# The last quad's negated row maxima as a product of 48 rows in PSUM, and the stacks of the last two quads issued last

## Chip, cores and metric

The kernel runs on 8 cores of one Trainium2 chip. Each pair of cores handles one batch row, and each core of the pair takes half of its query tokens (512). The metric is the device time of one execution in microseconds, that of the slowest core. Lower is better.

## The reference, cut to what matters

```python
# x: (4, 1024, 256), 16 heads of 16 features
qkv = x @ w_qkv.T + b_qkv                       # split into q, k, v by head
scores = einsum('bhqd,bhkd->bhqk', q * 0.25, k) + mask   # block-sparse: own block, and block 0
attn = softmax(scores)                          # subtracts the maximum of each row
x = layernorm(x + (attn @ v).reshape(B, L, D) @ w_out.T + b_out)
x = layernorm(x + moe(x))                       # top 8 of 64 experts, 2 shared experts
```

A query sees the keys of its own block of 128 tokens and those of block 0. The tokens of block 0 see all keys. The softmax needs the maximum of each row ahead of the exponential.

## The kernel before, in words

**Precision.** Each f32 matrix is held as a high and a low f16 part, and a product is a sum of products of parts.

**Stacks.** The 16 heads are four quads (`q` = 0 to 3) of two pairs (`c` = 0, 1). For the scores, the high and low parts of 32 features are stacked over 96 of the 128 partitions of `ks` (keys) and `qz` (queries), so that one product gives all of a pair's terms. The projections leave the parts in other partitions, so the stacks are filled by transfers inside SBUF, in four groups: group 0 is quad 0, pair 0; group 1 is quad 0, pair 1; group 2 is quad 1 (both pairs); group 3 is quads 2 and 3 (both pairs). A group has three transfers of keys and three of queries: 64 KB each in groups 0 and 1, 128 KB each in group 2, 256 KB each in group 3. SyncE (SP) issues the keys of group 0 and all the queries (`stack_keys`, L339; `stack_queries`, L348). GpSimd (POOL) issues the keys of groups 1, 2 and 3, then the load of FFN weight group 1 (`load_group`, L400, 1 MB from HBM), and then splits weight group after weight group into parts (L433 to L439). The load of weight group 0 is issued earlier, at about 12 us. SP and POOL have a DMA queue each.

**Maxima.** Per quad there are 12 blocks of maxima (`maxima`, L964 and L968, on TensorE; a reduction on VectorE, L652, in `maximum`), and then `rows` (L976, L978): three transposes by the identity that put the maxima, 16 of them (4 heads by 4 tiles of queries) for 128 columns each, into a bank of PSUM. VectorE (`max_rows`, L660 to L665) reduces them further and writes the negated maxima as two f16 rows of parts, `mrh` and `mrl` (16 partitions by 128). For each quad SP waits for these and then transfers both to rows 96 and 97 of the query stack `qz` (L373, 4 KB each, semaphore `s_row`). The key stack has a constant there, so the score product subtracts the maximum by itself.

**Scores.** A quad has six steps (`n` from 0 to 23, so steps 18 to 23 are the last quad's). `scores(n)` (L1011) issues the products of a step, each with a stationary operand of 128 key columns and a moving operand of 512, 128 or 64 queries, into two banks; the first step of a quad waits for `s_row[q]`. ScalarE takes the exponential of two banks at once (L493), and `sum_values` (L1022) multiplies by the values. A finished quad is copied by ScalarE (L501), transposed back (L985) and normalized by VectorE (L676, L678). `features` (L994) transposes a pair of quads.

**Order.** The order of blocks is computed by the lists at the top of the kernel (`ring_entries`, `ring_step`). The 24 blocks of maxima of quads 0 and 1 come before step 0, and some 11 blocks follow per six steps; `rows` of a quad comes after the second block of the next quad. So the rows of quad 0 are formed after two blocks of quad 1, and block 24 (the first of quad 2) is issued after step 0. The rows of the last quad are formed after step 15, and steps 16 and 17 follow ahead of step 18. The blocks of quad `q` wait for its stack group (`maxima`). PE, ACT and DVE go through their instructions in order.

**After attention** come the output projection, layer norm, router and the FFN (L881), in which TensorE is nearly always busy.

Of the kernel before, what the change touches and what calls it, by code (L numbers as in the profile page):

```python
# [7 lines left out]
TB = 128  # L8
# [3 lines left out]
def post_ln_block_kernel(  # L12
# [27 lines left out]
    f32, f16 = mybir.dt.float32, mybir.dt.float16  # L40
    ALU = mybir.AluOpType
    ACT = mybir.ActivationFunctionType
# [105 lines left out]
    def score_bank(n, e):  # L148
        return SCORE_PAIRS[score_pair[n]] + e

    ctx = ExitStack()
    with ctx:
        def sb(name, shape, dt=f32):
            return ctx.enter_context(nc.sbuf_tensor(name, shape, dt))

        def sem(name):
            return ctx.enter_context(nc.semaphore(name))
# [18 lines left out]
        ks = sb("ks", [128, NQ, 2, L], f16)  # L176
        qz = sb("qz", [128, NQ, 2, 2, Q], f16)
        hm = sb("hm", [128, 2])
        cwt = sb("cwt", [128, Q], f16)[:, :]
        ident_sw = sb("ident_sw", [128, 128], f16)[:, :]  # L180
        vs = sb("vs", [128, NB, NH, HD + 1])
# [60 lines left out]
        s_x = [sem(f"x_loaded{n}") for n in range(2)]  # L242
        s_small = sem("small_inputs_loaded")
        s_hm = sem("head_masks_set")
        s_isw = sem("scaled_identity_ready")
        s_raw = [sem(f"ffn_weights_loaded{r}") for r in range(2)]
        s_pool = sem("pool_setup_steps")
# [5 lines left out]
        s_high, s_low = sem("input_high_parts"), sem("input_low_parts")  # L253
        s_prj, s_vals = sem("projected"), sem("values_projected")
        s_qkh, s_qkl, s_v = sem("qk_high"), sem("qk_low"), sem("values_ready")
        STACK_LOADS = [6, 3, 3, 3]
        POOL_LOADS = [0, 3, 3, 3]
        s_stk = [sem(f"stacks_loaded{n}") for n in range(len(STACK_GROUPS))]
        s_key = [sem(f"keys_loaded{n}") for n in range(len(STACK_GROUPS))]
        s_row = [sem(f"max_rows_loaded{q}") for q in range(NQ)]  # L260
# [80 lines left out]
        def stack_queries(engine, group, signal):  # L341

            _, pairs = STACK_GROUPS[group]
            done = 3 * pairs[-1] + 2
            for part, places, ready in ((qmh, (0, 1), s_qkh), (qml, (2,), s_qkl)):
                engine.wait_ge(ready, evicted[done])
                for to, rows, quads, pair in stack_rows(group, places):
                    engine.dma_start(qz[to, quads, pair, :, :], part[rows, pair, :, :]).then_inc(signal, 16)  # L348

        @block.sync  # L350
        def _(sp):
            for step, (is_weight, n) in enumerate(INPUT_SPLITS):
                if is_weight:
                    sp.dma_start(wa[:, :, W_COLS[n]], w_attn[:, :, W_COLS[n]]).then_inc(s_w[n], 16)
                else:
                    sp.dma_start(xk[:, :, X_HALF[n]], x_keys[:, :, X_HALF[n]]).then_inc(s_x[n], 16)
                if step == 1:
                    sp.wait_ge(s_bzero, 1)
                    for j in range(2):
                        sp.dma_start(braw[64 * j:64 * j + 2, :], bias_rows).then_inc(s_blo, 16)  # L360
            sp.dma_start(rwraw, router_w).then_inc(s_small, 16)
            sp.dma_start(b2raw, b2).then_inc(s_small, 16)
            sp.dma_start(bcol[:, :], hidden_bias).then_inc(s_small, 16)

            sp.wait_ge(s_pool, 2)
            stack_keys(sp, 0, s_stk[0])
            for group in range(len(STACK_GROUPS)):
                stack_queries(sp, group, s_stk[group])

            for q in range(NQ):  # L370
                sp.wait_ge(s_free, ring_index("rows", q) + 1)
                for j, part in enumerate((mrh, mrl[:, :])):
                    sp.dma_start(qz[KROWS + j:KROWS + j + 1, q, :, :, :], part).then_inc(s_row[q], 16)  # L373


            sp.wait_ge(s_gt32, 1)
            sp.dma_start(gate_rows, gate_t).then_inc(s_grow, 16)
            sp.wait_ge(s_grow, 16)
            sp.wait_ge(s_st, NSTEPS)
            for n in range(PE_GATES // 4, NR // 4):  # L380
                if n - PE_GATES // 4 == 4:
                    for g in range(POOL_GROUPS + 2, NG):
                        sp.wait_ge(s_wlow, NP * (g - POOL_GROUPS - 1))
                        sp.dma_start(graw[g % 2][:, :], w_ffn[g, :, :]).then_inc(s_late[g % 2], 16)
                if n - PE_GATES // 4 >= 4:
                    sp.wait_ge(s_hc, 4 * (n - 4) + 4)
                for a in range(2):
                    rows = gate_rows[8 * n + a:8 * n + 8:2, :]
                    sp.dma_start(spread[n % 4][HALF * a:HALF * a + HALF, :, :],
                                 rows.unsqueeze(0).to_broadcast([HALF, 4, Q])).then_inc(s_spread[n % 4], 16)  # L390

            for t in range(NT):
                sp.wait_ge(s_n2[t // 2], t % 2 + 1)
                sp.dma_start(out[:, t, :], y[:, t, :]).then_inc(s_out, 16)
            sp.wait_ge(s_out, NT * 16)

        @block.gpsimd
        def _(pool):
            def load_group(g):
                pool.dma_start(graw[g % 2][:, :], w_ffn[g, :, :]).then_inc(s_raw[g % 2], 16)  # L400
# [17 lines left out]
            pool.wait_ge(s_blo, 2 * 16)  # L418
            split_bias(slice(0, B_OUT), 0)
            pool.wait_ge(s_x[1], 16)  # L420
            load_group(0)
            split_bias(slice(B_OUT, BW), 1)
            pool.memset(ident[:, :], 0.0).then_inc(s_pool, 1)
            pool.wait_ge(s_pool, 3)
# [17 lines left out]
                    load_group(g + 2)  # L442

            pool.wait_ge(s_pool, 4)
            for group in range(1, len(STACK_GROUPS)):
                stack_keys(pool, group, s_key[group])
            load_group(1)
            for g in range(POOL_GROUPS):
                split_group(g)

# [1 line left out]
        def _(act):  # L452
# [28 lines left out]
                values(n)  # L481
            act.wait_ge(s_pool, 4)
            act.activation(ident_sw, ident[:, :], ACT.Copy, scale=SW).then_inc(s_isw, 1)

            for n in range(NSTEPS):
                q, s = n // STEPS, n % STEPS
# [106 lines left out]
        def _(dve):  # L593
# [3 lines left out]
            for row in range(0, 128, 32):  # L597
                for e in range(2):
                    dve.memset(hm[row:row + 32, e:e + 1], SQ / (SX * SW) * (row // 32 % 2 == e)).then_inc(s_hm, 1)
            dve.memset(gx[:, :, :, :], -3.0e38).then_inc(s_gx, 1)  # L600
            for j, value in enumerate((EPS * (SX * SW)**2, EPS)):
                dve.memset(eps[:, j:j + 1], value).then_inc(s_init, 1)
            dve.memset(vs[:, :, :, :].rearrange("p t h d -> p (t h) d")[:, :, HD:HD + 1], 1.0).then_inc(s_init, 1)
# [33 lines left out]
                if n in (2, 3):  # L637
                    input_low(n + 2)
            small_halves()
            dve.wait_ge(s_gx, 1)  # L640

            def maximum(q, m, r):

# [10 lines left out]
            def max_rows(q, r):  # L654

                src = ps[0:16, ring_bank[r], 2 * TB:3 * TB]
                dve.wait_ge(s_ring, r + 1)
                if q >= 1:
                    dve.wait_ge(s_row[q - 1], 2 * 16)
                dve.reduce_max(src[:, 0:HALF], ps[0:16, ring_bank[r], 0:3 * HALF].rearrange("p (k n) -> p n k", k=3),  # L660
                               axis=AX.X).then_inc(s_fix, 1)
                dve.wait_ge(s_fix, q + 1)
                dve.tensor_scalar(mrh, src, -1.0 / SROW, None, ALU.mult).then_inc(s_mrh, 1)
                dve.wait_ge(s_mrh, q + 1)
                dve.scalar_tensor_tensor(mrl[:, :], src, -1.0 / SROW, mrh, ALU.mult, ALU.subtract)\  # L665
                    .then_inc(s_free, 1)

            def normalize(q, r):
                o = ps[:, ring_bank[r], :].rearrange("p (t g d) -> p t g d", t=NT, g=4)
                dve.wait_ge(s_ring, r + 1)  # L670
                if q == 0:
                    for n in range(len(STACK_GROUPS)):
                        if POOL_LOADS[n]:
                            dve.wait_ge(s_key[n], 16 * POOL_LOADS[n])
                    dve.wait_ge(s_stk[0], 16 * STACK_LOADS[0])
                dve.reciprocal(rc[q % 2][:, :, :], o[:, :, :, HD]).then_inc(s_rc, 1)  # L676
                dve.wait_ge(s_rc, q + 1)
                dve.tensor_tensor(att[:, :, 64 * q:64 * q + 64].rearrange("p t (g d) -> p t g d", g=4),  # L678
                                  o[:, :, :, 0:HD], rc[q % 2][:, :, :].unsqueeze(3).to_broadcast([128, NT, 4, HD]),
                                  ALU.mult).then_inc(s_free, 1)  # L680
# [189 lines left out]
        def _(pe):  # L870
# [127 lines left out]
            def scores(n):  # L998
                q, s = n // STEPS, n % STEPS
                u, c = s // 2, s % 2  # L1000
                if s == 0:
                    pe.wait_ge(s_row[q], 2 * 16)
                if score_before[n]:
                    pe.wait_ge(s_exp, score_before[n])
                elif n < 2:
                    pe.wait_ge(s_v, 3 + n)
                else:
                    pe.wait_ge(s_free, LAST_ROWS + 1)
                for i, dst, src, w in SCORE_PRODUCTS[u]:
                    for e in range(2):  # L1010
                        last = pe.matmul(ps[:, score_bank(n, e), dst:dst + w], ks[:, q, c, TB * i:TB * i + TB],  # L1011
                                         qz[:, q, c, e, src:src + w], start=True, stop=True)
                last.then_inc(s_st, 1)

            def sum_values(unit):
# [287 lines left out]
```

## Time and profile before

| | us |
|---|---|
| median of 3 runs | 213.65 (212.29 to 213.69) |
| the profiled execution's own time | 211.48 |
| its span on the slowest core (core 5) | 209.7 |
| spans of the eight cores | 205.4 to 209.7 |

The profiled execution is 2.17 below the median of the runs. Its span runs from the first to the last instruction of core 5; 1.8 us lie around it. Rows are of core 5 where nothing else is said. In rows of a timeline the columns are start, duration, engine, line, operation, output and input; "xN" merges N instructions, and the bracket has the idle time before them and what ended it.

### The profile page before, as it was taken

Reading aid. Unit: us, or ns where it says so; the run is one execution under the profiler, and the core shown is the slowest. Engines: PE = TensorE matmul, PEld = TensorE weight load, DVE = VectorE, ACT = ScalarE, POOL = GpSimd, SP = SyncE. Lnnn points to the kernel's source line nnn. Section 1 sums busy time; section 2 is a strip of 40 time slices with the busy share of each in tenths; the row PEclk is TensorE's granted clock in tenths of the full one; section 3 lists DMA queues with packets and bytes.
Section 4 is the critical chain, followed back from the end, with each engine's and each line's share of the span. In section 5 each row is a group of like instructions: output and inputs, shape, how many; then the busy total and the mean of one; then the engine's idle time right before and its main releaser. Section 6 shows DMA issues by size and latency. Waiting matters only on the chain.

```text
span 209.7 us, 4151 instructions; the slowest of 8 cores (205.4 to 209.7 us)
## 1 busy us (share of the span) xinstructions
PE 177.5 (85%) x1684; PEld 118.3 (56%) x1684; DVE 121.1 (58%) x252; ACT 107.2 (51%) x165; POOL 79.2 (38%) x103
## 2 busy tenths in 40 slices
PE   0379955197998948998999999999999999999990
PEld 0025643073555534677767666666666666666680
DVE  5234876089879430166675327769778644444474
ACT  3245511006564825656995446766667544444452
POOL 8982699399999999940000000000000000000000
PEclk9999999679999996999999999999999999999999
DMA  5863499990605050504000399994763600000002
GB/s 146 174 229 135 105 183 213 213 254 4 206 0 205 0 206 2 202 17 186 3 0 0 47 227 210 210 232 131 248 131 71 129 0 3 0 0 3 0 0 100
DMA packets 9002, 23.21 MB, mean 111 GB/s; under 512 B 1348, under 2 KB 3140, under 8 KB 7704
## 3 DMA queue, kind: packets, MB, share of 16 engines
q1 hardware_dynamic: 7352, 13.19, 28.1%
q0 software_dynamic: 1632, 9.77, 15.4%
q8 instruction: 13, 0.21, 0.4%
q14 instruction: 5, 0.04, 0.1%
HBM read 19.11 MB, written 0.66 MB: 94 GB/s over the span
## 4 chain that ended last, share of the span: by engine, by line
PE 68%; DMA 19%; DVE 6%; SPq 2%; ACT 2%; issue 2%; DVEq 0%; ACTq 0%
PE ps L881 52%; DMA qz<-mrl 9%; DMA qz<-xk 6%; PE ps L891 5%; DMA xk<-x_keys 4%; PE ps L1011 3%; PE ps L1022 2%; SPq L348 1%; DVE mx L652 1%; PE ps L897 1%; PE ps L1161 1%; PE ps L964 1%; SPq L373 1%; DVE xk L619 1%; DVE ps L660 1%
## 5 line engine op out<-in xcount | busy, mean ns | idle before, releaser
L881 PE MATMUL ps<-gh,probs 128*128 128x256 f16 x320 | 54.4, 273 | 0.0
L881 PE MATMUL ps<-xh,gh 128*128 128x512 f16 (+1 forms) x172 | 47.8, 364 | 0.7 <-ACT xh L505 0.7
L537 ACT ACTIVATE wa<-ps,bcol 128x512 f32<-128x512 f32 x40 | 27.3, 686 | 34.1 <-PE ps L881 34.1
L881 PE MATMUL ps<-gl,probs 128*128 128x256 f16 x160 | 43.6, 273 | 0.0
L881 PEld LDWEIGHTS ps<-gh,probs 128*128 128x128 f16 x320 | 31.3, 98 | 11.3
L493 ACT ACTIVATE probs<-ps 128x1024 f32<-128x1024 f32 (+1 forms) x24 | 21.9, 952 | 15.5 <-PE ps L1011 15.5
L439 POOL TENSOR_TENSOR gl<-graw,gh 128x512 f16<-128x512 f32 x24 | 26.9, 1145 | 0.0
L652 DVE TENSOR_REDUCE mx<-ps 128x2 f32<-128x512 f32 x32 | 20.3, 679 | 10.3 <-PE ps L964 10.2
L881 PE MATMUL ps<-xh,gl 128*128 128x512 f16 (+1 forms) x86 | 24.3, 364 | 0.0
L881 PEld LDWEIGHTS ps<-xh,gh 128*128 128x128 f16 x172 | 16.6, 98 | 11.2 <-ACT xh L505 1.2
L767 DVE TENSOR_TENSOR probs<-xk,probs 128x512 f16<-128x512 f32 x32 | 21.9, 684 | 0.1
L548 ACT ACTIVATE probs<-xk 128x512 f16<-128x512 f32 x32 | 19.9, 623 | 3.2 <-DVE xk L762 3.2
L964 PE MATMUL ps<-ks,qz 128*128 128x256 f16 x64 | 11.9, 292 | 9.7 <-DMA qz<-xk 7.7
L762 DVE TENSOR_TENSOR xk<-wa,qz 128x512 f32<-128x512 f32 x16 | 11.1, 691 | 14.4 <-ACT wa L537 14.4
L1011 PE MATMUL ps<-qz,ks 128*128 128x64 f16 (+2 forms) x176 | 13.9, 226 | 5.0 <-DMA qz<-mrl 5.0
L881 PEld LDWEIGHTS ps<-gl,probs 128*128 128x128 f16 x160 | 15.7, 98 | 1.8
L433 POOL TENSOR_SCALAR graw<-graw 128x512 f32<-128x512 f32 x24 | 14.1, 618 | 3.5 <-DMA graw<-w_ffn 3.4
L436 POOL TENSOR_SCALAR gh<-graw 128x512 f16<-128x512 f32 x24 | 14.1, 607 | 0.0
L891 PE MATMUL ps<-xh,wah 128*128 128x512 f16 (+2 forms) x20 | 5.5, 371 | 10.0 <-ACT xh L456 10.0
L881 PEld LDWEIGHTS ps<-xh,gl 128*128 128x128 f16 x86 | 8.4, 98 | 8.9
L470 ACT ACTIVATE vs<-ps 128x512 f32<-128x512 f32 x4 | 2.4, 598 | 21.0 <-PE ps L881 21.0
L1011 PEld LDWEIGHTS ps<-qz,ks 128*128 128x128 f16 x176 | 8.6, 99 | 7.5 <-DMA qz<-mrl 5.9
(148 smaller groups left out, 258.3 us busy)
## 6 DMA issues: line engine op xcount, KB each, us to landing
graw<-w_ffn POOLq DMA_DIRECT2D x8, 1024.0 KB, 6.4
qz<-gate_rows SPq DMA_DIRECT2D x8, 512.0 KB, 7.4
ks<-gate_rows SPq DMA_DIRECT2D x4, 512.0 KB, 17.1
graw<-w_ffn SPq DMA_DIRECT2D x2, 1024.0 KB, 6.8
wa<-w_attn SPq DMA_DIRECT2D x4, 256.0 KB, 7.9
xk<-x_keys SPq DMA_DIRECT2D x2, 512.0 KB, 6.3
qz<-xk SPq DMA_DIRECT2D x3, 256.0 KB, 12.7
ks<-kh POOLq DMA_DIRECT2D x2, 256.0 KB, 7.2
```

The lines of the kernel that those rows point to most:

```text
L433: pool.tensor_scalar(src[:, cols], src[:, cols], SW, 1.0, ALU.mult, ALU.mult).then_inc(s_split, 1)
L436: pool.tensor_scalar(high[:, cols], src[:, cols], 1.0, 1.0, ALU.mult, ALU.mult).then_inc(s_split, 1)
L439: pool.tensor_tensor(low[:, cols], src[:, cols], high[:, cols], ALU.subtract).then_inc(s_split, 1)
L493: act.activation(probs[unit % 2][:, 2 * c:2 * c + 2, 0:w], ps[:, score_bank(n, 0):score_bank(n, 0) + 2, 0:w], ACT.Exp, scale=HD**-0.5 / SQ ...
L537: act.activation(hs[c % 4], ps[:, c % U_BANKS, :], ACT.Silu, bias=bcol[:, c:c + 1], scale=1.0 / (SX * SW)).then_inc(s_silu, 1)
L548: act.activation(hh[c % 4], hc[c % 4], ACT.Copy).then_inc(s_hh, 1)
L652: dve.reduce_max(dst, src, axis=AX.X).then_inc(s_free, 1)
L767: dve.tensor_tensor(hl[c % 4], hc[c % 4], hh[c % 4], ALU.subtract).then_inc(s_hl, 1)
L881: last = pe.matmul(dst, s, m, start=start and n == 0, stop=stop and n == len(terms) - 1, skip_group_check=skip)
L891: pe.matmul(ps[:, n, dst], (wah, wal)[a][:, k, col0:col0 + 128], (xh, xl)[b][:, k, tokens], start=start and a == b == k == 0, stop=False, ...
L964: last = pe.matmul(ps[:, bank, 256 * (t % 2):256 * (t % 2) + 256], qz[:, q, c, e, TB * t:TB * t + TB], keys, start=True, stop=True)
L1011: last = pe.matmul(ps[:, score_bank(n, e), dst:dst + w], ks[:, q, c, TB * i:TB * i + TB], qz[:, q, c, e, src:src + w], start=True, stop=True)
```

## The change

- The last quad's maxima are no longer transferred. `max_rows` writes them for quad 3 into `last_rows` (48 partitions: the high parts in 0 to 15, the low parts in 32 to 47, zeros between). `row_pick` (48 by 16) holds 1024 times the identity in the same two sets of partitions. Each region of 128 or 64 queries of a score bank of quad 3 gets one more product: stationary is one column of `row_pick`, repeated to 128 columns, moving is the row block of `last_rows`. It adds the negated maximum to every key's row. The products of steps 18 to 23 are now the first parts of a sum.
- The semaphore wait of step 18 on the transfer goes. In its place, after the score products of step 18, TensorE waits for `max_rows` of quad 3 and for `row_pick`.
- The keys of group 3 are issued by SP, after the queries of group 2 and ahead of the queries of group 3, not by POOL.
- The load of weight group 1 is issued by POOL directly behind that of group 0, no longer behind the stacks.
- VectorE sets the two new tiles to zero at the start, ScalarE fills `row_pick`, and the waits of `normalize(0)` and `maxima` follow the new issuers.

```diff
-        STACK_LOADS = [6, 3, 3, 3]
-        POOL_LOADS = [0, 3, 3, 3]
+        STACK_LOADS = [6, 3, 3, 6]
+        POOL_LOADS = [0, 3, 3, 0]
@@ SP
             for group in range(len(STACK_GROUPS)):
+                if group == len(STACK_GROUPS) - 1:
+                    stack_keys(sp, group, s_stk[group])
                 stack_queries(sp, group, s_stk[group])
-            for q in range(NQ):
+            for q in range(NQ - 1):
                 sp.wait_ge(s_free, ring_index("rows", q) + 1)
@@ POOL
-            load_group(0)
+            for g in range(2):
+                load_group(g)
...
-            for group in range(1, len(STACK_GROUPS)):
+            for group in range(1, len(STACK_GROUPS) - 1):
                 stack_keys(pool, group, s_key[group])
-            load_group(1)
@@ ACT
+            act.wait_ge(s_gx, 3)
+            for row in (0, 32):
+                act.activation(row_pick[row:row + 16, :], ident[row:row + 16, row:row + 16], ACT.Copy, scale=SROW)\
+                    .then_inc(s_rpick, 1)
@@ DVE
+            dve.memset(last_rows[:, :], 0.0).then_inc(s_gx, 1)
+            dve.memset(row_pick[:, :], 0.0).then_inc(s_gx, 1)
...
-                if q >= 1:
+                if 1 <= q < NQ - 1:
                     dve.wait_ge(s_row[q - 1], 2 * 16)
...
+                high, low = (mrh, mrl[:, :]) if q < NQ - 1 else (last_rows[0:16, :], last_rows[32:48, :])
-                dve.tensor_scalar(mrh, src, -1.0 / SROW, None, ALU.mult).then_inc(s_mrh, 1)
+                dve.tensor_scalar(high, src, -1.0 / SROW, None, ALU.mult).then_inc(s_mrh, 1)
...
-                dve.scalar_tensor_tensor(mrl[:, :], src, -1.0 / SROW, mrh, ALU.mult, ALU.subtract)\
+                dve.scalar_tensor_tensor(low, src, -1.0 / SROW, high, ALU.mult, ALU.subtract)\
@@ PE, scores(n)
-                if s == 0:
+                if s == 0 and q < NQ - 1:
                     pe.wait_ge(s_row[q], 2 * 16)
...
-                                         qz[:, q, c, e, src:src + w], start=True, stop=True)
+                                         qz[:, q, c, e, src:src + w], start=q < NQ - 1 or dst == 0,
+                                         stop=q < NQ - 1,
+                                         skip_group_check=q == NQ - 1)
+                if q == NQ - 1:
+                    if s == 0:
+                        pe.wait_ge(s_free, LAST_ROWS + 1)
+                        pe.wait_ge(s_rpick, 2)
+                    for e in range(2):
+                        for i, dst, src, w in SCORE_PRODUCTS[u]:
+                            for j in range(0, w, TB):
+                                width, (t, col) = min(w, TB), divmod(src + j, TB)
+                                row = 4 * (2 * c + e) + t
+                                last = pe.matmul(ps[:, score_bank(n, e), dst + j:dst + j + width],
+                                                 row_pick[:, row:row + 1].to_broadcast([48, 128]),
+                                                 last_rows[:, col:col + width], start=False, stop=True,
+                                                 skip_group_check=True)
```

## Rows read from the trace of the kernel before

**Rows 1.** Spans and granted clock by core
```profile
core 2: 208.7 us, clock 0.972
...
core 5: 209.7 us, clock 0.973
```

**Rows 2.** The chain that ended last: start, duration, piece
```profile
28.39 12.81 DMA qz<-xk
...
45.33 4.00 DMA qz<-mrl
...
73.65 5.79 DMA qz<-mrl
...
139.71 65.17 PE ps L881 x462
```

**Rows 3.** Timeline of TensorE, 41 to 50 us
```profile
41.24 1.03 PE L964 MATMUL ps<-ks,qz 128*128 128x256 f16 x4 [6.94 <-DMA qz<-xk]
...
49.37 0.60 PE L1011 MATMUL ps<-qz,ks 128*128 128x512 f16 x2 [0.36 <-DMA qz<-mrl]
```

**Rows 4.** Timeline of VectorE, 31 to 51 us
```profile
31.52 2.48 DVE L652 TENSOR_REDUCE mx<-ps 128x2 f32<-128x512 f32 x4 [1.35 <-PE ps L964]
...
41.89 1.29 DVE L652 TENSOR_REDUCE mx<-ps 128x2 f32<-128x512 f32 x2 [6.96 <-PE ps L964]
...
44.40 0.28 DVE L665 SCALAR_TENSOR_TENSOR mrl<-ps,braw 16x128 f16<-16x128 f32 x1
...
50.23 1.34 DVE L652 TENSOR_REDUCE mx<-ps 128x2 f32<-128x512 f32 x2
```

**Rows 5.** Timeline of GpSimd, 27 to 44 us
```profile
27.72 0.57 POOL L400 DMA_DIRECT2D graw<-w_ffn  x1
...
37.74 0.61 POOL L400 DMA_DIRECT2D graw<-w_ffn  x1 [0.30 <-POOL gl L439]
41.71 2.35 POOL L433 TENSOR_SCALAR graw<-graw 128x512 f32<-128x512 f32 x4 [3.36 <-DMA graw<-w_ffn]
```

**Rows 6.** DMA queues, 32 to 34 us: packets, MB, share (q0 POOL's, q1 SP's)
```profile
q0 software_dynamic: 100, 0.34, 115.5%
q1 hardware_dynamic: 10, 0.01, 4.8%
```

**Rows 7.** DMA queues, 36 to 38 us
```profile
q0 software_dynamic: 51, 0.42, 72.6%
```

**Rows 8.** DMA queues, 40 to 42 us
```profile
q1 hardware_dynamic: 92, 0.29, 102.9%
```

**Rows 9.** Timeline of TensorE, 70 to 88 us
```profile
70.66 1.08 PE L1011 MATMUL ps<-qz,ks 128*128 128x128 f16 x20
...
75.25 0.66 PE L994 MATMUL ps<-ident,kl 128*128 128x128 f32 x4
79.48 1.89 PE L1011 MATMUL ps<-qz,ks 128*128 128x512 f16 x4 [3.57 <-DMA qz<-mrl]
...
87.99 0.39 PE L881 MATMUL ps<-wah,kh 128*128 128x256 f16 x2
```

**Rows 10.** The same work on TensorE of core 4
```profile
75.85 1.04 PE L1011 MATMUL ps<-qz,ks 128*128 128x512 f16 x4 [1.80 <-DMA qz<-mrl]
...
79.06 1.05 PE L1022 MATMUL ps<-probs,vs 128*17 128x512 f32 x8 [0.38 <-ACT braw L501]
...
80.54 0.85 PE L1011 MATMUL ps<-qz,ks 128*128 128x64 f16 x20
...
83.44 0.39 PE L881 MATMUL ps<-wah,kh 128*128 128x256 f16 x2
```

**Rows 11.** Windows: four engines' busy time, PEclk, DMA share, GB/s
```profile
80.00:82.00 2.00, 2.00 (x24) 0.81 (x26) 0.00 (x0) 1.45 (x2) 1.67 (x3) 0.50 0.00 0
```

**Rows 12.** DMA issues: count, KB each, us from issue to landing
```profile
qz<-xk SPq DMA_DIRECT2D x3, 256.0 KB, 12.7
```

**Rows 13.** Timeline of ScalarE, around 50 us
```profile
50.01 2.89 ACT L493 ACTIVATE probs<-ps 128x1024 f32<-128x1024 f32 x3 [2.00 <-PE ps L1011]
```

More of the change, by code:

```diff
@@ L178, in post_ln_block_kernel @@
         hm = sb("hm", [128, 2])
+        last_rows, row_pick = sb("last_rows", [48, TB], f16), sb("row_pick", [48, 16], f16)
         cwt = sb("cwt", [128, Q], f16)[:, :]
@@ L244, in post_ln_block_kernel @@
         s_hm = sem("head_masks_set")
+        s_rpick = sem("row_pick_ready")
         s_isw = sem("scaled_identity_ready")
@@ L639, in _ @@
             small_halves()
-            dve.wait_ge(s_gx, 1)
+            dve.wait_ge(s_gx, 3)
             def maximum(q, m, r):
@@ L674, in normalize @@
                             dve.wait_ge(s_key[n], 16 * POOL_LOADS[n])
-                    dve.wait_ge(s_stk[0], 16 * STACK_LOADS[0])
+                        else:
+                            dve.wait_ge(s_stk[n], 16 * STACK_LOADS[n])
                 dve.reciprocal(rc[q % 2][:, :, :], o[:, :, :, HD]).then_inc(s_rc, 1)
```

## The prediction

> **What bounds the kernel now.** I read the spans by core first: core 5 is the slowest at 209.7 us, core 2 is at 208.7, and both show a mean granted clock of 0.97 [rows 1]. Then the chain that ended last [rows 2]. From about 90 us on it is the FFN on TensorE, one piece of which alone has 65 us. Nothing there is touched, so what matters is when that stretch begins. Ahead of it the chain has two kinds of piece that the change aims at: a transfer of stacks, 12.81 us from 28.39 on, and transfers of the maxima rows, of which the last one has 5.79 us.
>
> The timeline of TensorE has the first as an idle time of 6.94 us that ends at 41.24, with the first block of maxima of quad 1 [rows 3]. VectorE has the same hole: 6.96 us, from 34.93 to 41.89 [rows 4]. The block waits for stack group 2, 384 KB of keys and 384 KB of queries. The queries are issued by SP at 26.4 to 28.4, and land only at 41.2. The queues tell why. POOL's queue holds the 768 KB of group 3's keys and from 27.72 the 1 MB of weight group 1 [rows 5], and in the window from 32 to 34 us it moves 100 packets where SP's queue moves 10 [rows 6]. So the queries of group 2 stand behind data that nobody needs before 42 us. (Group 3's queries, 256 KB each, show 12.7 us to landing [rows 12], from issues at 30.5 to 32.6: they land at 43.2 to 45.9, and group 3 is needed at 49.8.)
>
> The second hole is in the last quad: TensorE is idle for 3.57 us up to 79.48, when the rows of quad 3 have landed [rows 9]. Core 4 has 1.80 us there [rows 10].
>
> **Group 2 lands earlier.** In the new order POOL's queue has only the keys of groups 1 and 2 (576 KB) behind 22.8 us, and is empty at about 30. SP's queue alone moved 0.29 MB in 2 us [rows 8], so 0.145 MB per us. Of the 576 KB of queries of groups 1 and 2 about 0.43 MB are left at 28 us: 3 us. Group 2 should be complete at 31 to 32 us. TensorE and VectorE are through with quad 0 at 34.93, and some 0.8 us sooner if the wait of 1.35 us for group 1 [rows 4] halves. So both holes close, and quad 1's blocks start on VectorE at 34.1 instead of 41.89.
>
> **What is late next: group 3 and the rows of quad 0.** From 34.1 VectorE needs until block 24 what it took from 41.89 to 50.23, 8.3 us less some 0.5 of waits and of low clock [rows 4]: 41.9. But step 0 is issued ahead of block 24 and waits for the rows of quad 0. Their last writer is done 2.8 us after the start of quad 1 (44.40 plus 0.28, less 41.89), so at 36.9, and their transfer took 4.00 us when it stood behind nothing of its own queue [rows 2]: 41.0. Now it stands behind group 3, as SP issues all stacks first. Group 3 is 1.54 MB, all of it on SP's queue and from about 31.5 on: at 0.145 MB per us 10.6 us, so 42.1. POOL meanwhile issues the load of weight group 2 when it has split group 0. It starts to split 2.2 us earlier (three issues of keys and one load fewer), and its load goes out at 35.3 instead of 37.74 [rows 5]. A weight load moved 0.42 MB in 2 us at 73% of the engines [rows 7], so 1 MB takes 3.6 us of all engines, and group 3 ends at 45.7 if that comes wholly ahead of it. Group 3 lands between 42.1 and 45.7. I take 43.5, with the load partly behind it, and 44.3 for the rows of quad 0.
>
> Step 0 then starts at 44.3 instead of 49.37 [rows 3]: 5.1 us. TensorE idles some 3 us ahead of it, and after 3.57 us without work the granted clock was 0.50 from 80 to 82 us [rows 11]; I take off 0.4 us. The start is worth **4.7 us**. The ends: 7.0 us if the rows aren't held up (41.0, then VectorE's 41.9 is the bound), and 2.4 if they land at 46.5 with a low clock behind.
>
> The Trainium skill has a rule for two queues on one engine (DMA: Bandwidth & Descriptors, "Queues, rings and completion order"): each engine alternates between the queues that have work, a packet at a time. By that rule weight group 2, with its larger packets, would take its share but could not shut out group 3, and group 3 would land below 45.7. The trace agrees only in part: 10 packets against 100 in rows 6 is far from alternation. That is the worst of the rivals below.
>
> **Steps 1 to 17.** From step 0 on each quad takes the time it took: they are paced by VectorE's blocks and by the row transfers of quads 1 and 2. These follow their rows by one issue as before. All of it shifts together: 0.
>
> **The last quad.** TensorE is through with its work ahead of step 18 at 75.91 and then waits for the rows; without the transfer step 18 follows at once. The wait that is added, for `max_rows` of quad 3, ended at 73.08 before, 2.8 us sooner, so it costs nothing; if it did, everything on TensorE would queue behind it. What comes instead is products: 8 in each of the two first steps of the quad, 10 in each of the other four, 56 in all. A run of 20 score products of 128 and 64 queries took 1.08 us [rows 9], one with mostly 64 took 0.85 [rows 10]: 0.054 and 0.043 each. So 16 and 20 by 0.054 and 20 by 0.043, 2.8 us. Below, nothing is hidden but TensorE's waits in this stretch, 0.4 us; above, the nearest row of products that do not stream is 0.165 us each (four f32 transposes in 0.66 [rows 9]): 9.2 us. The stationary operand changes with each product, as it does in the score runs, so I take 2.8.
>
> On core 4, with a high clock, the last quad took 83.44 less 75.85, 7.6 us, with a wait of 0.38 for ScalarE in it that the products fill [rows 10]. So 7.2 and 2.8 make 10.0 us. On core 5 it is 87.99 less 75.91, 12.1 us: the wait of 3.57 and 8.5, of which a low clock behind the wait took about 0.9 [rows 9, 11]. The last quad gives **2.1 us** on core 5. (On core 4 it would lose: 1.8 and 7.6 against 10.0. But core 4 isn't the slowest.)
>
> The Trainium skill gives for a sustained stream of weight load and product 81 ns at 128 columns (TensorE: Matmul & The Clock Gate, "Back-to-back issue gap"). By that figure 56 products cost 4.5 us, and the last quad would give 0.4. The 20 in 1.08 us speak against it.
>
> **The rest.** Two small fills on VectorE lie in a stretch where it waits for the first input. Two small copies on ScalarE and their wait fall between the last values and the first exponential, where it is idle for 2.0 us [rows 13], and more of it in the new order as step 0 waits; without that cover they would cost 0.6. POOL's second load delays the identity by 0.6 us, from 17.1 to 17.7, and TensorE asks for it at 24.4. It shares the engines with group 0's stacks at about 18 to 21 us; these landed 2 us after issue, at 23.3, and are needed at 24.5; without that cover some 1 us. POOL runs 2.2 us and then, as weight group 1 is there, 3.36 us more ahead [rows 5], so its groups stay ahead of the FFN. `normalize(0)`'s new wait is for stacks that landed 20 us before. All 0.
>
> **Sum.** 4.7 and 2.1 are 6.8 us. The profiled execution has 211.48, its span 209.7 and 1.8 around it: 204.7. It lies 2.2 below the median of the runs, 213.65, so against that median the forecast is **206.9 us**. Core 2, where the same stack transfer landed 2.3 us later, gains more at the start, so it doesn't take over.
>
> **The rivals.**
> - *Full gain at the start*: the rows of quad 0 aren't held up, and VectorE is the bound from 34 us on. For it: group 3 may be through at 42. Against it: SP's queue is in order and rows come last. 7.0 and 2.1: 204.5. Chance 0.17.
> - *Group 3 behind the weight load*: the rows land at 46.5 and more. For it: rows 6. 2.4 and 2.1: 209.1. Chance 0.17.
> - *Dear products*: the products of 48 rows don't stream behind each other, say 0.11 us each, 6.2 us, so the last quad loses 1.3 us. 3.4 less: 210.2. Against it: stationaries change in the score runs too. Chance 0.08.
> - *Slower, by starvation*: POOL's queue shuts SP's out as in rows 6 for as long as a weight load is on its way. Then the 1 MB of group 3 left at 35.3 moves only after weight group 2, which took 10 us from issue to landing before (37.74 to 48.1), so at 45; there weight group 3 is issued (POOL splits in 9.6 us) and it waits again, to some 51 and then 5 us more: rows at 56, 6.6 later than now, less 2.1: 218.2. It decides from a landing of 53.6 on; at 51.5 the change is worth nothing. Against it: SP's queue moved 0.14 MB and then 0.29 MB per 2 us beside the weights after 36 us. Chance 0.05.
> - *It does not do what it says*: group 2 lands at 40 as before, as something else than POOL's data holds it (SP needed up to 2 us for an issue there). Then only the last quad is left: 211.6. Chance 0.05.
>
> **How the numbers follow.** The forecast has 0.48. Its own range is 205.5 to 208.5. The range that leaves out no more than 2 in 10 goes from 203.5, the full gain and some spread of the runs, to 210.0, group 3 late with products a little dearer. A measurement tells about 1% from no change, 2.1 us: 211.5 and below is faster. Faster: forecast, full gain, group 3 behind the load, most of dear products, and half of the last rival: 0.88. Within 1%: 0.07. Slower: 0.05.
>
> **What would show it.** In the profile after: no wait over 1 us of L964 for a stack transfer at quad 1, whose first block on VectorE stands near 34; step 0's scores at 43 to 46 behind a wait for the row transfer, with a low clock around it; no wait at step 18; in the last quad 56 more products and some 10.0 us from step 18 to the output projection; three row transfers. Wrong would be a wait at quad 1 that stays, a step 0 later than 47, or new products above 0.08 us each.

## The result, and the profile after

The changed kernel takes 214.87 us (median of 19 runs), the kernel before 212.67 (19 runs): 1.0103 of it, with an interval of 1.0076 to 1.0130. It is slower by 1%, where 3% faster was forecast. (One of the 19 runs, at 242.0, was disturbed and is left out of the ratio.) The two profiled executions took 216.04 and 211.48 us: they lie 4.6 us apart where the medians lie 2.2 apart, so what the rows below lose is about twice what the medians lose.

The spans of the cores go from 209.4 to 214.3 us, and core 3 is the slowest. Its chain that ended last shows what happened, above all in its first line here:

```profile
25.45 9.30 DVE braw L636
...
40.47 2.48 DVE mx L662 x4
...
46.61 5.79 DMA qz<-mrl
...
67.17 6.02 DMA qz<-mrl
```

An instruction that was on nobody's list took 9.3 us of the chain. It is VectorE's conversion of the FFN's output bias to f16 (`b2h` in `small_halves`, 128 by 256 elements). The timeline of VectorE around it, core 3:

```profile
25.12 0.33 DVE L634 TENSOR_SCALAR rwh<-probs 128x128 f16<-128x128 f32 x1
25.35 9.38 DVE L636 TENSOR_SCALAR braw<-probs 128x256 f16<-128x256 f32 x1
34.77 0.29 DVE L638 SCALAR_TENSOR_TENSOR rwl<-probs,rwh 128x128 f16<-128x128 f32 x1
...
35.31 2.48 DVE L662 TENSOR_REDUCE mx<-ps 128x2 f32<-128x512 f32 x4
...
40.47 2.48 DVE L662 TENSOR_REDUCE mx<-ps 128x2 f32<-128x512 f32 x4 [1.53 <-PE ps L976]
...
43.80 1.28 DVE L662 TENSOR_REDUCE mx<-ps 128x2 f32<-128x512 f32 x2
```

and that of GpSimd:

```profile
25.45 2.36 POOL L438 TENSOR_SCALAR graw<-graw 128x512 f32<-128x512 f32 x4
27.78 2.35 POOL L441 TENSOR_SCALAR gh<-graw 128x512 f16<-128x512 f32 x4
30.11 4.47 POOL L444 TENSOR_TENSOR gl<-graw,gh 128x512 f16<-128x512 f32 x4
34.88 0.61 POOL L404 DMA_DIRECT2D graw<-w_ffn  x1 [0.30 <-POOL gl L444]
```

The same conversion took 0.28 or 0.29 us before, on all eight cores. It now lasts until GpSimd's twelfth instruction on weight group 0 is done (34.58), and on all eight cores it has 9.38 to 9.41 us. In the kernel before GpSimd was issuing transfers at that time and split its first weights from 28.31 on, behind the load in [rows 5]. The two rows of before, VectorE's conversion and GpSimd's first split on core 5:

```profile
25.89 0.28 DVE L626 TENSOR_SCALAR braw<-probs 128x256 f16<-128x256 f32 x1
```

```profile
28.31 2.36 POOL L433 TENSOR_SCALAR graw<-graw 128x512 f32<-128x512 f32 x4
```

Now GpSimd is rid of the keys of group 3 and of that load, and starts at 25.45. VectorE's row starts 0.1 us ahead of it, but overlaps the row of VectorE's instruction before, which ends at 25.45 too; so the rows do not tell which of the two engines came first.

So quad 1's first block stands at 43.80 instead of 41.89 [rows 4], although it waits for no stack. Quad 0's blocks end at 43.88 on VectorE, where they ended at 34.93 before. The timeline of TensorE, core 3:

```profile
52.45 0.61 PE L1023 MATMUL ps<-qz,ks 128*128 128x512 f16 x2 [2.16 <-DMA qz<-mrl]
...
73.24 0.60 PE L1023 MATMUL ps<-qz,ks 128*128 128x512 f16 x2 [1.93 <-DMA qz<-mrl]
...
82.22 0.59 PE L1023 MATMUL ps<-qz,ks 128*128 128x512 f16 x2
82.75 0.62 PE L1036 MATMUL ps<-last_rows,row_pick 48*128 48x128 f16 x8
...
89.31 0.52 PE L1036 MATMUL ps<-last_rows,row_pick 48*128 48x64 f16 x10
...
92.42 0.39 PE L893 MATMUL ps<-wah,kh 128*128 128x256 f16 x2
```

Step 0 starts at 52.45 instead of 49.37 [rows 3]; as a mean over the cores at 52.0 against 49.0. Of these 3.1 us, 1.3 are the later maxima (`mrl` is written from 45.69 on instead of 44.40), and 1.8 the transfer of the rows, 5.79 us instead of 4.00 [rows 2]. From the start of step 0 to the end of the work ahead of step 18 TensorE takes 29.8 us on core 3, where core 5 took 26.5 before; 27.7 against 25.6 as a mean. The wait at step 18 is gone, as said. The FFN's first product stands at 97.6 as a mean, at 93.5 before.

### The profile page after: what moved, and what is told of

It is laid out like the page before. It is cut to its first block, busy times and chain, and to the rows that moved or that the text cites. A ratio compares the mean times of both kernels' runs of the same rounds, so it can differ in the third digit from the quotient of the medians.

```text
span 214.3 us, 4264 instructions; the slowest of 8 cores (209.4 to 214.3 us)
## 1 busy us (share of the span) xinstructions
PE 182.5 (85%) x1740; PEld 121.5 (57%) x1740; DVE 132.1 (62%) x254; ACT 108.0 (50%) x167; POOL 78.3 (37%) x100
## 4 chain that ended last, share of the span: by engine, by line
PE 75%; DVE 11%; DMA 9%; ACT 2%; issue 1%; SPq 1%; DVEq 0%; ACTq 0%
PE ps L893 52%; DMA qz<-mrl 6%; PE ps L1023 5%; PE ps L1049 5%; DVE braw L636 4%; PE ps L903 4%; DMA xk<-x_keys 4%; DVE mx L662 3%; PE ps L976 2%; PE ps L1036 1%; PE ps L980 1%; PE ps L1188 1%; PE ps L909 1%; DVE xk L629 1%; ACT xk L470 1%
## 5 line engine op out<-in xcount | busy, mean ns | idle before, releaser
L501 ACT ACTIVATE probs<-ps 128x1024 f32<-128x1024 f32 (+1 forms) x24 | 22.4, 953 | 17.6 <-PE ps L1023 14.2
L976 PE MATMUL ps<-ks,qz 128*128 128x256 f16 x64 | 12.9, 306 | 10.3 <-DVE mx L662 6.3
L774 DVE TENSOR_TENSOR xk<-wa,qz 128x512 f32<-128x512 f32 x16 | 11.1, 692 | 14.4 <-ACT wa L545 14.4
L1023 PE MATMUL ps<-qz,ks 128*128 128x64 f16 (+2 forms) x176 | 14.7, 229 | 4.1 <-DMA qz<-mrl 4.1
L903 PE MATMUL ps<-xh,wah 128*128 128x512 f16 (+2 forms) x20 | 4.9, 341 | 10.2 <-ACT xh L460 10.1
L976 PEld LDWEIGHTS ps<-ks,qz 128*128 128x128 f16 x64 | 5.1, 106 | 14.5 <-DVE mx L662 8.1
```

The costliest lines, as they stand in the source:

```text
L501: act.activation(probs[unit % 2][:, 2 * c:2 * c + 2, 0:w], ps[:, score_bank(n, 0):score_bank(n, 0) + 2, 0:w], ACT.Exp, scale=HD**-0.5 / SQ ...
L903: pe.matmul(ps[:, n, dst], (wah, wal)[a][:, k, col0:col0 + 128], (xh, xl)[b][:, k, tokens], start=start and a == b == k == 0, stop=False, ...
L976: last = pe.matmul(ps[:, bank, 256 * (t % 2):256 * (t % 2) + 256], qz[:, q, c, e, TB * t:TB * t + TB], keys, start=True, stop=True)
```

## The experiments

Two theories. **Port**: VectorE's conversion and GpSimd's splits want the same way into SBUF, and the new order makes them meet. **Products or transfers**: the loss comes from the 56 products, or from stacks and rows that land late. Each ratio is to the kernel before on the same chip. The runs stood on three chips, on which the kernel before had medians of 212.1 to 212.6 us, so differences of times between groups of runs are good to about 0.5 us.

**Parts.** `order_only` is the kernel before with the diff's edits on SP and POOL alone (and the wait of `normalize(0)` that goes with them), `tail_only` the changed one with these undone.

> Before, with the new issue order alone (keys of group 3 on SP, weight group 1 loaded early), rows of quad 3 still transferred. Port theory: VectorE's f32-to-f16 copy of the FFN bias (0.28 us before) again starts within 0.2 us of GpSimd's first weight split and is held until the last of its 12 instructions, 9.4 us, so this part alone carries the loss: 2 to 4 us slower than before (ratio 1.01 to 1.02). Rival, the products are the loss: the copy's time is of no account and this kernel is 3 us or more faster than before, as its stacks land early.

> The products in place of the last transfer alone, all issues in the old order. Port theory: no long copy on VectorE, the last quad takes 10.2 us from step 18 to the output projection, and the kernel is 0 to 2 us faster than before (ratio 0.99 to 1.00). Rival, the products are the loss: 2 us slower or more.

`order_only`: 215.48, ratio 1.0151 (1.0113 to 1.0189); the conversion has 9.39 to 9.41 us on every core. `tail_only`: 210.62, ratio 0.9907 (0.9872 to 0.9942). The products gain 1% and the order loses 1.5%. On the slowest core of `order_only` the hold is there without any product:

```profile
25.67 9.39 DVE L628 TENSOR_SCALAR braw<-probs 128x256 f16<-128x256 f32 x1
```

**One wait more.** GpSimd's first split waits for the small conversions.

```diff
+            pool.wait_ge(s_init, SETUP_DVE + 4)
             for g in range(POOL_GROUPS):
                 split_group(g)
```

> The changed kernel, with one wait more: GpSimd begins to split weights only when VectorE's small conversions are done. Port theory: the copy takes 0.3 us again, GpSimd starts 1 us later, VectorE's first block of maxima stands at 28 to 30 us (when stack group 0 is there) instead of 35.3, and the kernel is 3 to 6 us faster than the changed one, 1 to 4 us faster than before. Rival, late stacks (weight loads in front of group 0, the rows of quad 0 behind group 3): step 0 stays near 50 us, since it waits for a transfer that is as late as before, and less than 1.5 us is won.

207.91, ratio 0.9780 (0.9749 to 0.9810): 3.2% less than the changed kernel, more than expected, from a wait that delays GpSimd by 0.9 us. VectorE on the slowest core, then GpSimd:

```profile
24.58 0.29 DVE L637 TENSOR_SCALAR braw<-probs 128x256 f16<-128x256 f32 x1
...
28.09 1.29 DVE L663 TENSOR_REDUCE mx<-ps 128x2 f32<-128x512 f32 x2 [2.56 <-PE ps L977]
...
48.36 0.69 DVE L663 TENSOR_REDUCE mx<-ps 128x2 f32<-128x512 f32 x1 [4.82 <-PE ps L977]
```

```profile
25.62 2.35 POOL L438 TENSOR_SCALAR graw<-graw 128x512 f32<-128x512 f32 x4 [0.86 <-DVE braw L641]
```

So the hold made the loss, and it goes when the two are kept apart. Quad 1's first block now stands at 33.3 to 38.9 on VectorE, and no core waits for group 2. What is late now is seen too: group 0 (2.56 us of idle time; the first blocks stand at 24.8 to 30.4 by core, 24.4 to 26.8 before) and the rows of quad 0 with group 3 (4.82). Step 0 starts at 45.4 to 46.9.

The new order alone with the same wait:

> The new issue order alone, with GpSimd waiting for VectorE's small conversions, last quad as before. If the parts add up: this is to the changed kernel with the wait (0.978 of before) what before is to the products alone (0.991), so 0.985 to 0.99 of before. Rival, the order is worth nothing of itself: 1.00.

206.76, ratio 0.9752 (0.9717 to 0.9786), where 0.985 to 0.99 was expected. The gain is the order's. Beside it the products add nothing (0.9780, and the intervals overlap), so the gains don't add up as expected.

**The hold without the change.** In the kernel before, the four conversions are moved behind the sixth block of maxima.

> The kernel before, with nothing changed but the place of VectorE's four small conversions: they come after the sixth block of maxima, at about 30 us, in the middle of GpSimd's split of weight group 0. Port theory: the first of them that meets the split takes until GpSimd's last instruction of the group at about 37.5 us, some 7 us instead of 0.3, in a kernel without any part of the change. It lies beside the wait for group 2 (to 41 us), so the time grows by 0 to 4 us. Rival, the copy is long only for data or memory that the change moved: 0.3 us here.

The slowest core's VectorE:

```profile
29.01 4.07 DVE L624 TENSOR_SCALAR rwh<-probs 128x128 f16<-128x128 f32 x1
32.99 1.26 DVE L626 TENSOR_SCALAR braw<-probs 128x256 f16<-128x256 f32 x1
34.29 1.12 DVE L628 SCALAR_TENSOR_TENSOR rwl<-probs,rwh 128x128 f16<-128x128 f32 x1
35.33 1.37 DVE L630 SCALAR_TENSOR_TENSOR braw<-probs,braw 128x256 f16<-128x256 f32 x1
```

Some 7.8 us for 1.2 us of work, in a kernel without any part of the change, and 0.9968 (0.9930 to 1.0006) in time, since the wait for group 2 covers it (2.76 us of it are left on this core). It was not one hold of 7 us as expected: the first instruction got in when GpSimd went over from its multiplications to its subtractions, and each later one waited for about one subtraction (1.14 us).

Six of the eight cores do so. On cores 0 and 4 all four conversions get in between GpSimd's multiplications, and it is GpSimd that loses a little as well. Core 0, VectorE and then GpSimd:

```profile
27.63 0.63 DVE L624 TENSOR_SCALAR rwh<-probs 128x128 f16<-128x128 f32 x1
28.18 0.73 DVE L626 TENSOR_SCALAR braw<-probs 128x256 f16<-128x256 f32 x1
```

```profile
26.86 2.52 POOL L433 TENSOR_SCALAR graw<-graw 128x512 f32<-128x512 f32 x4
```

These four take 2.36 us on core 1. On cores 0 and 4 each conversion has 0.57 to 0.83 us, beside the same splits, where it has 0.22 to 0.42 alone: longer, but no long hold.

**Which forms are held.** ScalarE does the two conversions of one input; the two of two inputs stay on VectorE.

```diff
+            act.activation(rwh[:, :, :], rwraw, ACT.Copy, scale=SW).then_inc(s_init, 1)
+            act.activation(b2h, b2raw, ACT.Copy, scale=SW).then_inc(s_init, 1)
```

> The changed kernel, with VectorE's two conversions of one input (f32 to f16, SBUF to SBUF) done by ScalarE instead, which takes some 0.4 us each there; the two of two inputs stay on VectorE, and GpSimd waits for nothing. Port theory: ScalarE's copies are not held. VectorE's first one of two inputs starts beside or behind GpSimd's first split; if it is held too, its row has up to 9 us and nothing is won; if only the one-input form is held over all 12 instructions, its row has at most some 1.2 us (as beside the subtractions in the run with late conversions) and the kernel is 3 to 6 us faster than the changed one. Rival to the port: no difference to the changed kernel, with short rows on VectorE.

213.77, ratio 1.0078 (1.0044 to 1.0112): the first of the cases named, nothing is won. ScalarE's copies took 0.31 and 0.41 us. VectorE's instruction of two inputs was held in place of the other:

```profile
25.56 9.45 DVE L641 SCALAR_TENSOR_TENSOR braw<-probs,braw 128x256 f16<-128x256 f32 x1
```

So both forms are held. The reductions of maxima, which read PSUM, ran beside the splits at 0.62 us each as ever.

The Trainium skill has this rule (SBUF — State Buffer, "Who interferes with whom"): VectorE's second pair of SBUF ports is GpSimd's only one, a VectorE instruction in a two-port mode or with two inputs in SBUF contends for it, and whoever comes second is blocked until the first is done. The traces agree as to the forms. In place of one GpSimd instruction, though, VectorE waited for all twelve, 9.4 us. The runs show the hold and which instructions it takes; that a shared port is the reason rests on the page.

**The weight load.** The changed kernel with the load of weight group 1 back behind the stack keys, then the same with GpSimd's wait and with the rows of quad 0 on ScalarE's DMA queue, and this last with the early load.

> The changed kernel with the load of weight group 1 back behind the stack keys; nothing else. GpSimd then issues one transfer more (0.57 us) before its first split. Port theory: the split starts some 0.6 us behind VectorE's second conversion instead of 0.1, so that conversion is done, 0.3 us instead of 9.4, and this kernel is at least as fast as the one in which GpSimd waits (207.9), 3 to 4% faster than the changed one. Rival, what costs is that VectorE's conversions lie beside GpSimd's weight work at all: as slow as the changed kernel.

> The same with the load of weight group 1 behind the stack keys. Group 0 lands by 24.5 instead of 27 or later, so the first block of maxima stands at 25 to 26. Group 2 shares the engines with the weight load and lands at 34 to 37. Ends between 0 and 2 us below the run with the early load if group 0 matters, above it if group 2 and 3 do.

> The changed kernel with GpSimd's wait, and the rows of quad 0 issued by ScalarE on its own DMA queue. Queue theory (the rows stand behind group 3 in SP's queue, 38.8 to 46.8 us): they land by 43, step 0 starts at 42 to 44 instead of 46.9, and 2 to 4 us are won over 207.9 unless group 3 itself is late, which then shows as a wait of the first block of quad 2. Rival, the rows are late because all 16 DMA engines are full: they land at 46 again.

`load1_late`: 211.76, ratio 0.9951 (0.9917 to 0.9985). The conversion took 0.83 us on all cores, and the two behind it, which lie beside GpSimd's first multiplications, 0.66 and 0.82: no long hold. But the kernel is 3.9 us slower than the one with GpSimd's wait, as 1 MB of weights stands before groups 2 and 3 again: VectorE waits up to 4.8 us at quad 1, and step 0 starts at 44.1 to 51.8. So the expectation missed: the early load is worth more than its harm to group 0. `late_waits_act_rows` says the same with 211.93 (0.9992; 0.9957 to 1.0028) and has step 0 at 46.3 to 49.5 us, after a wait of 7.0 for group 2 on its slowest core. `waits_act_rows`: 207.42, ratio 0.9791 (0.9753 to 0.9828), no gain. On their own queue the rows were issued at 36.57 and 37.18 on the slowest core and took 8.2 and 9.2 us all the same. By core the later transfer has 4.2 to 9.6 us; on SP's queue, in `after_pool_waits`, it has 3.7 to 9.7. So it is not mainly the place in SP's queue that delays them (step 0 starts 1.1 us sooner as a mean, at 43.4 to 46.5); from 34 to 44 us the DMA engines are full, with shares of 0.94 to 1.13:

```profile
qz<-braw ACTq DMA_DIRECT2D x1, 4.0 KB, 8.2
qz<-mrl ACTq DMA_DIRECT2D x1, 4.0 KB, 9.2
```

**Weight group 2 out of the way.** GpSimd loads it behind the split of group 1.

```diff
-                if g + 2 < NG:
-                    load_group(g + 2)
+                for later in {0: (), 1: (2, 3)}.get(g, (g + 2,)):
+                    if later < NG:
+                        load_group(later)
```

> The changed kernel with GpSimd's wait, and weight group 2 loaded behind the split of group 1 (some 10 us later) instead of in front of it. Engine theory (group 3 and the rows of quad 0 share the 16 engines with 1 MB of weights from 35 us on): the rows land 2.5 to 4 us sooner, step 0 starts at 42 to 44 instead of 45.4 to 46.9, the kernel takes 204 to 205.5. Rival, SP's queue is bound by its own packets: step 0 stays at 46, 208.

> The same with the last quad's rows transferred as before. If the products are worth anything once the order is mended, this is slower than the run with products; by the two earlier runs (206.8 without them, 207.9 with) it is the same or 1 us faster: 203 to 205.

Step 0 came to 41.6 to 44.6 us, about as expected (without the products to 41.2 to 44.5), and the time did not follow: 212.32, ratio 0.9997 (0.9965 to 1.0028), against 207.91, where 204 to 205.5 was expected; without the products 210.13, ratio 0.9885 (0.9847 to 0.9924), where 203 to 205 was. VectorE and GpSimd of the slowest core of the first, in the layer norm:

```profile
87.21 0.17 DVE L744 RECIPROCAL rstd<-std 128x2 f32<-128x2 f32 x1
87.41 4.90 DVE L747 SCALAR_TENSOR_TENSOR nmr<-mv,rstd 128x1 f32<-128x1 f32 x1
92.23 0.53 DVE L749 TENSOR_SCALAR probs<-ps,mv,rstd 128x256 f32<-128x256 f32 x1
```

```profile
87.81 4.48 POOL L444 TENSOR_TENSOR gl<-graw,gh 128x512 f16<-128x512 f32 x4
```

A product of one element per partition is held for 4.9 us, to the end of GpSimd's last subtraction (92.29): the same hold. On the eight cores the longest such row has 2.6 to 4.9 us, without the products 0.2 to 5.1. Attention came earlier and GpSimd later, so they met. Before, GpSimd was done at 91.07 on core 5 and this row had 0.16 us at 93.58.

To settle it, VectorE scales the even tiles out of PSUM itself, so the product is gone:

```diff
-                dve.scalar_tensor_tensor(nmr[:, t:t + 1], mv[:, t, 0:1], -1.0, rstd[:, t:t + 1],
-                                         ALU.mult, ALU.mult).then_inc(s_nm, 1)
+                dve.tensor_scalar(y[:, t, :], attended(t), mv[:, t, 0:1], rstd[:, t:t + 1],
+                                  ALU.subtract, ALU.mult).then_inc(s_y, 1)
```

> The run with weight group 2 loaded late (212.3; with products), and the first layer norm without VectorE's one-element product of two inputs in SBUF (128x1, held up to 4.9 us there): VectorE scales the even tiles itself out of PSUM, as it does the odd ones. Port theory: nothing in the layer norm is held, the 3 to 5 us come back, the FFN starts at 86 to 90 us and the kernel takes 206 to 208. Rival, the end of GpSimd's splits holds the FFN by the weights themselves or by later work: 211 or more.

> The same with the last quad's rows transferred as before (210.1 with the held product). Port theory: 205 to 208, and since step 18 waits for nothing or for up to 4.8 us by core, the same as with the products within 1 us. Rival as above: 209 or more.

207.23, ratio 0.9759 (0.9694 to 0.9824), with the products, and 204.75, ratio 0.9668 (0.9607 to 0.9729), without: 5.1 and 5.4 us back. The two were expected within 1 us of each other and lie 2.5 apart. The last is the fastest kernel of the study. Nothing in the layer norm is held, as core 4 of the run with products shows, VectorE first and then GpSimd beside it:

```profile
88.68 0.54 DVE L744 TENSOR_SCALAR probs<-ps,mv,rstd 128x256 f32<-128x256 f32 x1
89.14 0.53 DVE L746 TENSOR_SCALAR probs<-ps,mv,rstd 128x256 f32<-128x256 f32 x1
```

```profile
87.38 2.35 POOL L441 TENSOR_SCALAR gh<-graw 128x512 f16<-128x512 f32 x4
```

## Why the prediction was wrong

*Group 2 lands earlier*: right in what it says of the transfer. No block of quad 1 waited for it on any core, 5.6 to 10.0 us of wait before, nor in `after_pool_waits`, where quad 1 starts as early as 33.3. The clause "quad 1's blocks start on VectorE at 34.1" was wrong for the changed kernel, 43.80.

**The step that failed** is under *The rest*: "POOL runs 2.2 us and then 3.36 us more ahead, so its groups stay ahead of the FFN … All 0". The earlier start of the splits was priced by who waits for the weights, and not by what GpSimd's work does to VectorE beside it. Two rows of before, VectorE's conversions at 25.8 to 26.8 and GpSimd's first split at 28.31, stood 1.5 us apart, and the change moved one over the other (GpSimd's start by 2.9 us, where 2.2 was taken). The price was 9.1 us on VectorE, and 7.0 us in the time: 207.91 in `after_pool_waits`, 214.87 in the changed kernel. None of the rivals named it; the slower one (starvation) had another mechanism. The range did not reach 214.87 for that reason, and "0.88 faster" was far too sure of a sum whose zeros had been priced only by who waits for whom.

*What is late next*: the mechanism was right, only to be seen with the hold gone. Step 0 then starts at 45.4 to 46.9, where 44.3 was taken and 46.5 was the bound: mis-sized by 1.1 to 2.6 us. Group 3 does share the engines with weight group 2 (without that load 41.6 to 44.6). "SP's queue is in order and rows come last" was at most 1.1 us of it, as the run on ScalarE's queue shows.

*Group 0*: "needed at 24.5 … all 0" missed as well. With two weight loads ahead its transfers took 7.2 to 8.0 us to land instead of 2.0 to 2.1 on the slowest core. On core 3 that lies under the hold; with the hold gone it costs up to 3.6 us.

*The last quad*: right on its own, for the slowest core. 92.42 less 82.22 is 10.2 us, where 10.0 was forecast. Eight products fill 0.55 us, ten of mixed width 0.56, ten narrower ones 0.45, in all 3.1 us for 56 where 2.8 was taken: 0.056 us each. The 81 ns for 128 columns of the Trainium skill (TensorE: Matmul & The Clock Gate, "Back-to-back issue gap") don't show here: the eight, all of 128 columns, take 69 ns each. `tail_only` gains 0.93%, 2.0 us, where the term was 2.1. As a mean over the cores, from the end of the work ahead of step 18 to the output projection, it is only 11.1 against 10.2 us: the gain is that of the cores that waited longest. What the prediction took wrong is that this adds to the order's gain. With the order mended, step 18's wait has 0.7 to 2.3 us (`order_only_waits`) where core 5 had 3.57, and the 3.1 us of products are no gain any more: 207.91 against 206.76, 212.32 against 210.13, 207.23 against 204.75, each time with them dearer (in the second pair beyond the intervals of the ratios).

*Steps 1 to 17 shift together: 0*: missed, by 2.1 us as a mean and 3.2 on the slowest core. It is as large a part of the loss as the later start of step 0: on the slowest cores 3.1 and 3.2, less 1.9 in the last quad, make the 4.4 us by which the output projection starts later. TensorE waits for the rows of quads 1 and 2 longer than before, up to 2.1 us (1.93 at step 12 on core 3, whose rows are issued at 66.63 and 67.17, as GpSimd issues 1 MB of weights at 66.74). And behind the waits at steps 0 and 12 the granted clock was 0.50 (1.2 GHz, the lower of its two levels) from 54 to 56 and from 74 to 76 us; after them the engine had idled 2.16 and 1.93 us. In `after_pool_waits` the stretch has 26.6 us as a mean, 1.0 more than before.

The forecast of 206.9 is 1.0 below what the change does with the one wait (207.91), so the hold is 7.0 of the 8.0 us that were missed. The closeness of the rest is in part luck: against the kernel before on its chip that run gains 4.7 us where 6.8 were forecast, and the forecast set out from 213.65, a median of 3 runs that lies 1.0 above the one of 19. That 206.9 is also what `order_only_waits` does (206.76), the change without its products and with one wait, is luck too.

**What stays open.** Why VectorE's instruction waits for all twelve of GpSimd's in one place (9.4 us) and slips in between two subtractions in the other (1.1 to 1.4 us) is not told by these runs. Nor is why the conversions got in between the multiplications in `load1_late` and on two cores of `before_late_halves`: that they lie beside GpSimd's work is not enough for the long hold, and the moment at which they meet it seems to count. What the longer stretch of steps 0 to 17 is made of was read from the trace of the changed kernel and not tested by a run of its own.

## What to carry to other kernels

When a step is moved, list what it will now run beside, on every engine, and not only who waits for it. Above all look for an instruction of 0.3 us that reads SBUF on VectorE while GpSimd is in a long row of its own: before a long GpSimd stretch starts, let it wait for such small work, or have that work read PSUM or go to ScalarE, all of it. And two gains that both come out of the same waits don't add: time each part alone, and again on the mended rest.

## What the runs showed of the hardware that was not expected

- A VectorE instruction of 0.28 us was held for 9.4 us by a row of twelve GpSimd instructions, on eight cores of eight, and one of a single element per partition for 4.9 us. In `load1_late`, on eight cores of eight, conversions beside the same GpSimd work took 0.66 and 0.82 us. Reductions and scalings out of PSUM beside the same work took what they always take (0.62 and 0.53 us).
- The two row transfers of 4 KB took 8.2 and 9.2 us on a queue of their own while the DMA engines were full (shares of 0.94 to 1.13; by core the later one has 4.2 to 9.6), and later ones, issued by SP, 1.7 and 1.8 us.
